# Reordering the opening loads of a four-layer image network on one core: statistics first, small loads on the sync queue, later loads moved into later stages

## The chip, the cores and the metric

The kernel runs on one core of a Trainium2 chip. Its time is device microseconds from launch to end, as the median of several runs. The profiler records one further execution; its rows are in microseconds from the start of the span. Engines are named as in the profile: PE is TensorE, DVE is VectorE, ACT is ScalarE, POOL is GpSimd, SP is SyncE, the sync engine. A name with a q behind it (SPq, ACTq) is that engine's instruction queue, where DMAs are issued.

## The reference

Four images of 128 channels and 32x32 points pass four layers. The change touches the entry of the first layer and the loading of what the third needs.

```python
# layer 0: attention over the 1024 points of each image
h = group_norm(x, 8 groups, gn_gamma, gn_beta)          # statistics over 16 channels x 1024 points
q, k, v = split(einsum('oc,bchw->bohw', qkv_w, h) + qkv_b)
attn = softmax(q k^T / sqrt(32))                        # 4 heads of 32
x = x + proj_w (attn v) + proj_b
# layer 1: attention over a 5x5 window of each point, 8 heads; layer 2 (attn): linear attention over channels
# layer 2 (ffn): eight experts, all of them used, with batch norms between
w = softmax(mean_b(x) @ Wr + br)
h = relu(bn(x @ W1[e] + b1)); h = relu(bn(h @ W2[e] + b2)); y = sum_e w[e] * (h @ Wo[e] + bo)
# layer 3: global and local attention, then a graph attention over 524288 edges that chooses 2 of 4 experts
```

## The kernel before, in words

All four images stay in SBUF as k.x_cm (128 channels x 4 x 1024). The program is a row of stages; each is a block in which every engine has its own instruction list, and the engines meet at its end.

**The opening** is the function begin. It holds the loads of nearly all parameters and the normalisation and the query, key and value products of image 0:

- SP issues image 0, then the list `straight`: w_kv, w_o2, the three weights of the mixtures (m1, m2, mo, 512 KB each, in rows of 512 bytes), small ones, six `wide` and five `gat` vectors, each spread from DRAM to all 128 partitions, and images 1 to 3. Behind these 25 loads it stores the parts of the queries and keys to DRAM (Opening.store, L975), waits for that, and issues the first half of the loads that bring them back as stacks (start_stacks, L600).
- ACT issues two pressing weights (qkv and projection), then 24 rows of a parameter table (L412), then ten more weights into `raw` (L404). Later it issues the other half of the stacks.
- PE turns the pressing weights (turn(0)), then the table, when all its rows are in (turn(1), the entry None of `order`), averages the moments over a group's channels (L923), and runs six products (L937, L940). Then it waits for every load and turns the rest of `raw`.
- DVE fills ones (L441), copies turned weights and parameter columns out of PSUM (L439), takes statistics and normalises (Opening.normalise, L907 to L919), subtracts the rounded parts (L967, L970), and then works out small constants and the bounds for the edge lists (make_bounds, L3162 on).
- POOL makes constant matrices (make_constants), fills memory, and lists indices for make_bounds.

A float32 query or key is split in three bfloat16 parts. The parts go to DRAM and come back as stacks, six DMAs of 256 KB on each of the two queues; the attention's score products read them (L691).

**After the opening** a loop runs over images 0 to 2, and image 3 follows. For each image there is a dense attention stage (dense_attention). Beside it, EdgeSplit has SP load a piece of the edge list (L2894) and store its results (L2940 on). Then come the stages of the local attention. Its first stage also holds the next image's Opening: the same normalisation and products, and in the stage after it the stacks are loaded. linear_attentions, mixture_weights and batch_normed_mixtures follow; the last reads m1, m2 and mo (L1692, L1705).

Of the kernel before, what the change touches and what calls it, by code (L numbers as in the profile page):

```python
# [9 lines left out]
ALU = mybir.AluOpType  # L10
# [3 lines left out]
P = 128  # L14
B, IMG = 4, 32
# [266 lines left out]
def begin(nc, k, w, parts, pad):  # L282

    with ExitStack() as c:
# [23 lines left out]
        for name in ("L0_conv_qkv_w", "L0_conv_proj_w", "L1_conv_w_out", "L3_attn_g_in_w", "L3_attn_g_out_w",  # L308
# [9 lines left out]
                    (k.m1[:], w["L2_ffn_W1"].rearrange("e d h -> d e h")),  # L318
                    (k.m2[:], w["L2_ffn_W2"].rearrange("e d h -> d e h")),
                    (k.mo[:], w["L2_ffn_Wo"].rearrange("e d h -> d e h")),  # L320
# [17 lines left out]
        order = [0, None] + list(range(1, len(groups)))  # L338
# [11 lines left out]
        def _(pool):  # L350
# [6 lines left out]
            nc.gpsimd.memset(k.stacks[STACK:STACK + 3, 1, 0:3], 1.0).then_inc(v_cleared, 1)  # L357
            pool.wait_ge(v_cleared, 3)
# [3 lines left out]
            make_constants(nc, k, link, False)  # L362

        @block.sync
        def _(sp):
            sp.dma_start(*images[0]).then_inc(image_in, 16)
            for out, in_ in straight:
                sp.dma_start(out, in_).then_inc(loaded, 16)
            opened.store(sp)
            start_stacks(sp, k, 32, 0)  # L370
            sp.wait_ge(loaded, 16 * n_loads)

        @block.tensor
        def _(pe):
            def turn(i):
# [3 lines left out]
                for t, tile in enumerate([table[:]] if j is None else groups[j][0]):  # L379
                    last = nc.tensor.transpose(bank_of(i)[:, t * P:(t + 1) * P], tile, k.ident[:])  # L380
# [5 lines left out]
            pe.wait_ge(rows_in, 16 * len(rows))  # L386
# [8 lines left out]
        def carry_turned(i):  # L395
            j = order[i]
            out = k.cols[:].unsqueeze(1) if j is None else groups[j][1]
# [3 lines left out]
        def _(act):  # L401
            def load(i):
                first, source = sum(n_tiles[:i]), sources[i]
                return act.dma_start(raw[:, first:first + n_tiles[i], :].rearrange(  # L404
                    "p (r q) n -> p r q n", q=source.shape[1] // P), source.rearrange("(r p) (q n) -> p r q n", p=P, n=P))

            for i in range(PRESSING):
                load(i).then_inc(pressing_in, 16)
# [9 lines left out]
            for j in range(2):  # L418
                v = C_MOE + E1 * (4 + 5 * j)
                nc.scalar.activation(k.bn[:, j, 0, :], k.cols[:, v:v + E1], ACT.Sqrt,  # L420
                                     bias=k.eps[:, 1:2]).then_inc(scaled, 1)
# [8 lines left out]
            opened.carry_off(act, 5)  # L430
            start_stacks(act, k, 32, 1)

        @block.vector
        def _(dve):
# [6 lines left out]
            nc.vector.memset(k.stacks[STACK:STACK + 3, 1, 3:8], 1.0)  # L441
# [11 lines left out]

            w_kv = k.w_kv[:].rearrange("p (g d) -> p g d", d=32)
# [12 lines left out]
            dve.wait_ge(scaled, 2)  # L467
# [8 lines left out]
            make_bounds(nc, k, dve, link, whole, listed)  # L476

# [112 lines left out]

def start_stacks(queue, k, hd, j):
# [18 lines left out]
def dense_attention(nc, k, hd, o_cm, bias, w_out, finish, beside=None):  # L610
# [3120 lines left out]
```

## Time and profile before

| | |
|---|---|
| median of 3 runs | 2409.27 us (2408.57 to 2413.84) |
| the profiled execution | 2417.09 us, span 2415.4 us |
| PE busy | 1921.4 us, 80% of the span |
| DVE busy | 1585.7 us, 66% |
| ACT busy | 1043.1 us, 43% |
| POOL busy | 697.7 us, 29% |
| mean granted clock of PE | 0.87 of full |
| first product of the first attention | 57.82 us from the span's start |

The shares are means over the whole span. The change works on the first 58 us, so the timeline, the waits and the DMA queues of that part are read, and not the shares.

### The profile page before, as it was taken

The numbers are of one execution on the slowest core, as the hardware profiler recorded it, in microseconds if no ns is written. First come the engines' busy times: TensorE is split into PE (matmuls) and PEld (weight loads), VectorE is DVE, ScalarE is ACT, GpSimd is POOL, SyncE is SP. The second block draws the span as 40 slices with busy tenths as digits, with TensorE's granted clock in tenths as the row PEclk, the third lists the DMA queues.
The fourth block names the chain that finished last, engine by engine and source line by source line (L and its number), as shares of the span: only waits on it lengthen the run. The fifth ranks groups of instructions, "written<-read, shape, count | busy, mean of one in ns | idle before, by whom it ended". The sixth has DMA issues, their size and how long they took to land. (4 is left out here: it accounts for less than half of the span.)

```text
span 2415.4 us, 27152 instructions
## 1 busy us (share of the span) xinstructions
PE 1921.4 (80%) x9142; PEld 905.3 (37%) x9142; DVE 1585.7 (66%) x3703; ACT 1043.1 (43%) x1734; POOL 697.7 (29%) x679
## 2 busy tenths in 40 slices
PE   2976886888599756679986888878888987997894
PEld 1323422333243223546652222322322323784554
DVE  4787777868686865655745576566566564654877
ACT  1433142233304215535542667656656564114464
POOL 3303600630171031014442212322313213025740
PEclk8987998889689878879996999988989987768987
DMA  7003100300130000021002111001101000005100
GB/s 199 1 21 71 32 2 26 78 17 20 32 72 1 21 8 1 1 88 36 1 29 67 42 32 39 29 25 32 44 16 37 18 3 17 1 1 112 10 6 36
DMA packets 54679, 79.91 MB, mean 33 GB/s; under 512 B 16865, under 2 KB 27735, under 8 KB 54304
## 3 DMA queue, kind: packets, MB, share of 16 engines
q1 hardware_dynamic: 44806, 69.14, 9.8%
q10 hardware_dynamic: 6426, 7.99, 1.5%
q0 software_dynamic: 3328, 1.28, 1.2%
q8 instruction: 63, 1.03, 0.2%
q14 instruction: 56, 0.46, 0.1%
HBM read 49.84 MB, written 24.68 MB: 31 GB/s over the span
## 5 line engine op out<-in xcount | busy, mean ns | idle before, releaser
L2475 DVE TENSOR_REDUCE f_half_max<-f_ring 128x1 f32<-128x512 f32 x512 | 334.1, 684 | 276.0 <-PE f_ring L2138 275.2
L2358 ACT ACTIVATE f_probs<-f_ST 128x512 f32<-128x512 f32 x512 | 293.0, 597 | 210.9 <-PE f_ST L2165 206.6
L2138 PE MATMUL f_ring<-f_stacks 96*128 96x512 bf16 x512 | 207.4, 406 | 52.8 <-DVE f_half_max L2475 25.9
L809 DVE TENSOR_REDUCE att_half_max<-att_ring 128x1 f32<-128x512 f32 x256 | 162.6, 684 | 82.4 <-PE att_ring L691 81.2
L2165 PE MATMUL f_ST<-f_stacks 99*128 99x512 bf16 x512 | 204.5, 405 | 11.6 <-ACT f_probs L2358 11.6
L792 ACT ACTIVATE att_probs<-att_ST 128x1024 f32<-128x1024 f32 x128 | 129.4, 1024 | 153.3 <-PE att_ST L716 153.1
L2182 PE MATMUL f_O<-f_probs,f_v_ext 128*32 128x512 f32 x1024 | 154.1, 677 | 0.0
L2138 PEld LDWEIGHTS f_ring<-f_stacks 96*128 96x128 bf16 x512 | 50.6, 99 | 247.9 <-DVE f_half_max L2475 151.7
L716 PE MATMUL att_ST<-stacks 96*128 96x512 bf16 (+1 forms) x512 | 137.5, 397 | 0.0
L734 PE MATMUL att_O<-att_probs,v_ext 128*64 128x512 f32 x512 | 131.4, 639 | 6.6 <-DVE att_den L828 6.6
L1279 DVE TENSOR_TENSOR loc_weighed<-loc_wide,l_pad 128x512 f32<-128x512 f32 x200 | 124.6, 683 | 18.1 <-PE loc_wide L1233 13.3
L1725 ACT ACTIVATE bm_h<-bm_ps,bn 128x512 f32<-128x512 f32 x128 | 99.6, 778 | 78.2 <-PE bm_ps L1692 72.9
L691 PE MATMUL att_ring<-stacks 96*128 96x512 bf16 x256 | 94.5, 423 | 42.1 <-DMA stacks<-parts_dram 23.6
L1748 POOL TENSOR_TENSOR bm_h<-bm_h,bm_mix 128x512 f32<-128x512 f32 x64 | 81.7, 1299 | 159.8 <-ACT bm_h L1725 87.8
L3211 POOL DMA_INDIRECT ti_row<-features,slot_from x104 | 106.8, 1027 | 49.5 <-issue 49.5
L1261 POOL TENSOR_TENSOR loc_partial<-loc_partial,loc_weighed 128x512 f32<-128x512 f32 x88 | 110.1, 1273 | 13.9 <-DVE loc_weighed L1279 10.5
L1090 POOL MEMSET loc_padded<- 104x1296 f32 x4 | 4.7, 1179 | 375.7 <-POOLq L43 375.7
L1239 PE MATMUL loc_acc<-loc_weighed,turned 128*128 128x512 f32 x208 | 110.2, 614 | 0.3
L2046 PE MATMUL f_ring<-f_hot 128*64 128x64 bf16 x1024 | 90.7, 366 | 7.9 <-DVE f_hot L2493 7.9
L2046 PEld LDWEIGHTS f_ring<-f_hot 128*64 128x64 bf16 x1024 | 87.2, 275 | 23.1 <-issue 13.3
L2493 DVE TENSOR_SCALAR f_hot<-f_xn 128x256 bf16<-128x256 bf16 x512 | 72.3, 219 | 34.9 <-issue 20.1
L2746 PE MATMUL gm_ps<-xn_cm,x 128*128 128x512 f32 x128 | 65.2, 637 | 21.7 <-ACT turned L2810 11.6
(597 smaller groups left out, 3702.5 us busy)
## 6 DMA issues: line engine op xcount, KB each, us to landing
f_stacks<-f_parts SPq DMA_DIRECT2D x192, 64.0 KB, 2.2
parts_dram<-l_parts SPq DMA_DIRECT2D x8, 768.0 KB, 3.6
stacks<-parts_dram SPq DMA_DIRECT2D x24, 256.0 KB, 9.4
stacks<-parts_dram ACTq DMA_DIRECT2D x24, 256.0 KB, 10.4
f_parts<-f_parts SPq DMA_DIRECT2D x8, 768.0 KB, 3.6
es_raw<-L_ffn_edge_index SPq DMA_DIRECT2D x8, 512.0 KB, 5.3
bm_mix<-mix SPq DMA_DIRECT2D x8, 512.0 KB, 9.3
xn_cm<-x SPq DMA_DIRECT2D x4, 512.0 KB, 3.5
```

What stands on the lines that cost most here:

```text
L716: last = nc.tensor.matmul(ST[:, s % 2, n * BANK:(n + 1) * BANK], k.stacks[0:rows, 1, per * h + j, m * P:(m + 1) * P], k.stacks[0:rows, 0, ...
L734: last = nc.tensor.matmul(O[at:at + width, :], k.v_ext[:, m, h, :], probs[:, s % probs_ring, n * BANK:(n + 1) * BANK], start=(m == 0), sto ...
L792: nc.scalar.activation(probs[:, s % probs_ring, :], ST[:, s % 2, :], ACT.Exp).then_inc(probs_ready, 1)
L809: nc.vector.tensor_reduce(half_max[:, h % 2, t, n:n + 1], ring[:, i % RING], AX.X, ALU.max, negate=True).then_inc(reduced, 1)
L1239: nc.tensor.matmul(acc[:, n], w_out, weighed[:, (i - LAG) % RING], start=(j == 0), stop=False).then_inc(summed, 1)
L1279: nc.vector.tensor_tensor(o_, a, v, ALU.mult).then_inc(weighed_ready, 1)
L2046: last = nc.tensor.matmul(bank[64 * a:64 * a + 64, 0:64], low, high, start=(start and m == ms[0]), stop=(stop and m == ms[-1]), tile_posit ...
L2138: nc.tensor.matmul(ring[:, i % RING], f.stacks[0:STACK, 0, at, t * P:(t + 1) * P], f.stacks[0:STACK, 1, at, n * BANK:(n + 1) * BANK], star ...
L2165: nc.tensor.matmul(ST[:, i % HALVES], f.stacks[0:STACK + 3, 1, h % HEADS, m * P:(m + 1) * P], f.stacks[0:STACK + 3, 0, h % HEADS, n * BANK ...
L2182: last = nc.tensor.matmul(O[at:at + 32, :], f.v_ext[:, h // HEADS % 2, m, h % HEADS, :], f.probs[:, s % PROBS, n * BANK:(n + 1) * BANK], s ...
L2358: nc.scalar.activation(f.probs[:, s % PROBS, n * BANK:(n + 1) * BANK], ST[:, i % HALVES], ACT.Exp).then_inc(probs_ready, 1)
L2475: nc.vector.tensor_reduce(f.half_max[:, h % 2, t, n:n + 1], ring[:, i % RING], AX.X, ALU.max, negate=True).then_inc(reduced, 1)
```

## The change

- Image 0 is still SP's first load. DVE takes its statistics (now a method of their own, Opening.collect) before it copies anything. In the loop's local attention collect and normalise stand one behind the other, as before.
- The parameter table is filled in two parts. Five rows (`near`: the group norm's scale and shift, the query/key/value bias, the projection's bias, layer 1's bias) stay on ACT's queue and are turned first. The other 19 rows (`far`) move to SP's queue and are turned with the remaining weights.
- Ten weight loads into `raw` move from ACT's queue to SP's, between the far rows and `straight`.
- m1, m2 and mo leave the opening; SP loads them in linear_attentions with a semaphore of their own, for which PE waits at the start of batch_normed_mixtures.
- Images 1 to 3 leave the opening; each is loaded in the dense stage of the image before it, behind the edge loads, and SP waits for it at the end of that stage.
- ACT runs a square root on one column as soon as the first constants are there. The roots for the batch norms move from ahead of the first product's copy to the end of ACT's list, ahead of its half of the stacks, and wait for the far columns.
- make_bounds moves from the end of DVE's list to between normalise and subtract.
- The ones rows of k.stacks are filled by one POOL instruction of 8192 columns at the end of POOL's list, and no longer by DVE (5120 columns) and POOL (3072 columns, ahead of the index lists).

```diff
-        images = [(k.x_cm[:, b], w["x"][b].rearrange("c h w -> c (h w)")) for b in range(B)]
-        straight += images[1:]
-        PRESSING = 2
-        n_loads = len(straight) + len(sources) - PRESSING
+        PRESSING, NEAR = 2, 5
+        near, far = rows[:NEAR], rows[NEAR:]
+        n_loads = len(straight) + len(far) + len(sources) - PRESSING
...
         def _(sp):
-            sp.dma_start(*images[0]).then_inc(image_in, 16)
+            sp.dma_start(k.x_cm[:, 0, :], image(w, 0)).then_inc(image_in, 16)
+            sp.wait_ge(cleared, 1)
+            for r, a in far:
+                load_row(sp, r, a).then_inc(loaded, 16)
+            for i in range(PRESSING, len(sources)):
+                load(sp, i).then_inc(loaded, 16)
             for out, in_ in straight:
                 sp.dma_start(out, in_).then_inc(loaded, 16)
             opened.store(sp)
...
             turn(0)
-            pe.wait_ge(rows_in, 16 * len(rows))
+            pe.wait_ge(rows_in, 16 * NEAR)
             turn(1)
...
-            for r, a in rows:
-                v = as_rows(a)
-                act.dma_start(table[r:r + v.shape[0], :], v).then_inc(rows_in, 16)
-            for i in range(PRESSING, len(sources)):
-                load(i).then_inc(loaded, 16)
+            for r, a in near:
+                load_row(act, r, a).then_inc(rows_in, 16)
             act.wait_ge(made, FIRST_CONSTANTS)
+            nc.scalar.activation(centre[:, 0:1], k.eps[:, 0:1], ACT.Sqrt).then_inc(scaled, 1)
             opened.root(act)
...
-            nc.vector.memset(k.stacks[STACK:STACK + 3, 1, 3:8], 1.0)
+            dve.wait_ge(image_in, 16)
+            opened.collect(link)
             carry_off(0)
             carry_off(1)
             dve.wait_ge(off, 2)
             link(nc.vector.tensor_scalar(k.qb[:, 0:1], k.cols[:, C_QKV_B:C_QKV_B + 1], 32 ** -0.5, None, ALU.mult))
-            dve.wait_ge(image_in, 16)
             opened.normalise(dve, link)
+            make_bounds(nc, k, dve, link, whole, listed)
             opened.subtract(dve, nc.vector)
...
+            act.wait_ge(off, 3)
+            for j in range(2):
+                v = C_MOE + E1 * (4 + 5 * j)
+                nc.scalar.activation(k.bn[:, j, 0, :], k.cols[:, v:v + E1], ACT.Sqrt,
+                                     bias=k.eps[:, 1:2]).then_inc(scaled, 1)
             start_stacks(act, k, 32, 1)
...
             def _(sp):
                 beside.load(sp, edges_loaded)
+                if next_image is not None:
+                    sp.dma_start(*next_image).then_inc(image_in, 16)
                 beside.store(sp, edges_folded, edges_stored)
+                if next_image is not None:
+                    sp.wait_ge(image_in, 16)
...
+        @block.sync
+        def _(sp):
+            for out, name in ((k.m1[:], "W1"), (k.m2[:], "W2"), (k.mo[:], "Wo")):
+                sp.dma_start(out, w[f"L2_ffn_{name}"].rearrange("e d h -> d e h")).then_inc(k.mixtures_in, 16)
...
+            pe.wait_ge(k.mixtures_in, 48)
             for x in range(runs + LAG):
```

## Rows read from the trace of the kernel before

**Rows 1.** Waits from 0 to 75 us: engine, line, released by: us, times, longest.

```profile
PE att_ring L691 <- DMA stacks<-parts_dram: 23.6, 1, 23.6
...
PE ps_w L380 <- DMA table<-L_attn_gn_b: 7.9, 1, 7.9
```

**Rows 2.** Stretches: length, busy PE, PEld, DVE, ACT, POOL, clock, DMA share, GB/s.

```profile
25.00:30.00 5.00, 4.42 (x10) 1.51 (x9) 1.07 (x1) 3.52 (x5) 0.00 (x0) 1.00 0.68 275
...
50.00:55.00 5.00, 0.00 (x0) 0.00 (x0) 0.00 (x0) 0.00 (x0) 0.00 (x0) 0.50 1.08 218
```

**Rows 3.** Timeline: start, us, engine, line, operation; up to the normalised image.

```profile
5.92 1.08 PE L380 MATMUL ps_w<-ident,raw 128*128 128x128 f32 x4 [5.92 <-DMA raw<-L_conv_proj_w]
...
15.92 1.42 DVE L907 BATCH_NORM_STATS2 op_stats<-xn_cm 128x6 f32<-128x512 f32 x2
...
17.62 0.52 DVE L909 SCALAR_TENSOR_TENSOR op_s<-op_s 128x1 f32<-128x1 f32 x1
...
18.82 0.16 DVE L911 COPY op_s<-op_ps 128x2 f32<-128x2 f32 x1 [0.68 <-PE op_ps L923]
...
19.01 0.83 DVE L912 TENSOR_TENSOR op_s<-op_s 128x1 f32<-128x1 f32 x1
...
20.12 1.28 ACT L928 ACT_TABLE_LOAD   x1 [20.12 <-DVE op_s L913]
...
21.74 0.16 DVE L915 RECIPROCAL op_s<-op_s 128x1 f32<-128x1 f32 x1 [1.71 <-ACT op_s L928]
...
22.52 0.81 DVE L919 TENSOR_SCALAR b_h<-xn_cm,op_s 128x1024 f32<-128x1024 f32 x1
```

**Rows 4.** Timeline, from the normalised image to the first attention product.

```profile
28.93 1.22 DVE L967 TENSOR_TENSOR b_qk<-b_qk,l_parts 128x1024 f32<-128x1024 f32 x1 [5.60 <-ACT l_parts L960]
...
33.86 1.50 SPq L975 DMA_DIRECT2D parts_dram<-l_parts  x2
...
39.51 3.03 SPq L600 DMA_DIRECT2D stacks<-parts_dram  x6
...
57.82 0.59 PE L691 MATMUL att_ring<-stacks 96*128 96x512 bf16 x1 [23.64 <-DMA stacks<-parts_dram]
```

**Rows 5.** Timeline, issues of loads on the two queues in the opening.

```profile
3.32 0.27 ACTq L412 DMA_DIRECT2D table<-L_conv_b_out  x1
...
9.67 0.27 ACTq L412 DMA_DIRECT2D table<-L_attn_gn_b  x1
...
13.46 3.31 SPq L368 DMA_DIRECT2D gat<-L_ffn_ln_gamma  x1
...
17.86 1.55 ACTq L404 DMA_DIRECT2D raw<-L_attn_w_qkv  x1
...
19.95 3.08 SPq L368 DMA_DIRECT2D xn_cm<-x  x3
```

**Rows 6.** DMA queues, 12 to 20 us: packets, MB, share; q1 SP's, q10 ACT's.

```profile
q10 hardware_dynamic: 1400, 0.80, 38.8%
q1 hardware_dynamic: 863, 0.36, 22.2%
```

**Rows 7.** Timeline, POOL; then durations of line L1118, ns min/median/max.

```profile
6.40 2.66 POOL L357 MEMSET stacks<- 3x3072 bf16 x1
...
18.99 2.83 POOL L224 TENSOR_SCALAR_AFFINE_SELECT spread<-spread 60x640 bf16<-60x640 bf16 x3
...
172.96 1.18 POOL L1090 MEMSET loc_padded<- 104x1296 f32 x1 [91.39 <-POOLq L43]
...
L1118 DVE TENSOR_TENSOR loc_prod<-l_pad x104: 680/684/693, 172.9 to 844.0; 128x512 f32<-128x512 f32 x104
```

**Rows 8.** Timeline, first and last of make_bounds; then SP's longest wait, 60-860 us.

```profile
43.70 0.06 DVE L3164 MEMSET left<- 128x3 f32 x1
...
46.96 0.48 DVE L3177 MEMSET gat_num<- 128x512 f32 x1 [0.17 <-DVE gat_den L3177]
...
SPq L2940 <- DVE es_count L2920: 342.1, 4, 87.2
```

More of the change, by code:

```diff
@@ L362, in _, with load_row, load @@
             make_constants(nc, k, link, False)
+            nc.gpsimd.memset(k.stacks[STACK:STACK + 3, 1], 1.0).then_inc(v_cleared, 1)
+        def load_row(queue, r, a):
+            v = as_rows(a)
+            return queue.dma_start(table[r:r + v.shape[0], :], v)
+        def load(queue, i):
+            first, source = sum(n_tiles[:i]), sources[i]
+            return queue.dma_start(raw[:, first:first + n_tiles[i], :].rearrange(
+                "p (r q) n -> p r q n", q=source.shape[1] // P), source.rearrange("(r p) (q n) -> p r q n", p=P, n=P))
         @block.sync
         def _(sp):
-            sp.dma_start(*images[0]).then_inc(image_in, 16)
+            sp.dma_start(k.x_cm[:, 0, :], image(w, 0)).then_inc(image_in, 16)
[4 more added lines that the diff above has]
+                load(sp, i).then_inc(loaded, 16)
             for out, in_ in straight:
@@ L378, in turn @@
                     pe.wait_ge(off, i - 5)
-                for t, tile in enumerate([table[:]] if j is None else groups[j][0]):
-                    last = nc.tensor.transpose(bank_of(i)[:, t * P:(t + 1) * P], tile, k.ident[:])
+                if j == "near":
+                    last = nc.tensor.transpose(bank_of(i)[:, 0:C_MOE], table[0:C_MOE, :], k.ident[0:C_MOE, 0:C_MOE])
+                else:
+                    for t, tile in enumerate([table[:]] if j == "far" else groups[j][0]):
+                        last = nc.tensor.transpose(bank_of(i)[:, t * P:(t + 1) * P], tile, k.ident[:])
                 last.then_inc(turned, 1)
@@ L396, in carry_turned @@
             j = order[i]
-            out = k.cols[:].unsqueeze(1) if j is None else groups[j][1]
+            if j in columns:
+                return k.cols[:, columns[j]], bank_of(i)[:, columns[j]]
+            out = groups[j][1]
             return out, bank_of(i)[:, 0:out.shape[1] * P].rearrange("p (k n) -> p k n", n=P)
@@ L401, in _ @@
         def _(act):
[L402 to L405, printed above, removed]
             for i in range(PRESSING):
-                load(i).then_inc(pressing_in, 16)
+                load(act, i).then_inc(pressing_in, 16)
             act.wait_ge(cleared, 1)
-            for r, a in rows:
-                v = as_rows(a)
-                act.dma_start(table[r:r + v.shape[0], :], v).then_inc(rows_in, 16)
-            for i in range(PRESSING, len(sources)):
-                load(i).then_inc(loaded, 16)
+            for r, a in near:
+                load_row(act, r, a).then_inc(rows_in, 16)
             act.wait_ge(made, FIRST_CONSTANTS)
+            nc.scalar.activation(centre[:, 0:1], k.eps[:, 0:1], ACT.Sqrt).then_inc(scaled, 1)
             opened.root(act)
             act.wait_ge(off, 2)
[L418 to L421, printed above, removed]
             for j in range(2):
@@ L452, in _ @@
             dve.wait_ge(loaded, 16 * n_loads)
+            dve.wait_ge(scaled, 3)
             w_kv = k.w_kv[:].rearrange("p (g d) -> p g d", d=32)
@@ L588, with image @@
 AHEAD = 2
+def image(w, b):
+    return w["x"][b].rearrange("c h w -> c (h w)")
 def start_stacks(queue, k, hd, j):
@@ L607, in exercise, with dense_attention @@
                      stop=True)
-def dense_attention(nc, k, hd, o_cm, bias, w_out, finish, beside=None):
+def dense_attention(nc, k, hd, o_cm, bias, w_out, finish, beside=None, next_image=None):
     heads = P // hd
@@ L1127, in _ @@
                 if opened is not None:
+                    opened.collect(link)
                     opened.normalise(dve, link)
```

33 lines of the change are left out of this document (15 added, 18 removed).

## The prediction

> **What bounds the kernel now.** The change touches the opening of the program, so I read only what stands between its start and the first product of the first attention. The list of waits of the first 75 us comes first: TensorE waits 23.6 us there for the stacks to come back from DRAM, and before that 7.9 us for the last of the 24 parameter rows [rows 1]. In the table by stretches neither it nor VectorE, ScalarE or GpSimd does anything from 50 to 55 us; only the DMA engines are at work [rows 2]. So the end of the opening is the landing of the stacks, and what sets it is the time at which they can be issued.
>
> The timeline gives the chain that leads there. The projection weights were in and turned at 5.92. VectorE takes the statistics of image 0 only at 15.92, since in its program they stand behind the copy of the parameter columns, which waits for all 24 rows. The moments end at 18.14, the group means are read at 18.82, the variance is ready at 20.04, then ScalarE loads its table (1.28 us, from 20.12), the reciprocal starts at 21.74 and the normalised image ends at 23.33 [rows 3]. From there the six products, roundings and subtractions run to the stores of the parts, issued at 33.86 and by 35.36; the stacks are issued at 39.51 and the first product runs at 57.82 [rows 4]. That last 18.3 us is 3 MB through 16 DMA engines, and the change does not touch it.
>
> **The change, part by part.** *Statistics first.* They now wait for image 0 alone. Its landing has no row. The projection weights on the other queue, the nearest, were issued from 1.32 and could be turned at 5.92 [rows 3], while image 0 and the mixture weights moved; image 0 is issued at 0.81, and the same 4.5 us give 5.3. As it is eight times the size, up to 7 is possible; the statistics would then end at 9.2 and the gain shrink by 1.2. The statistics take what they took, 15.92 to 18.14, 2.22 us: moments at 7.5. The five near rows are ACT's 3rd to 7th loads, out by 3.59 [rows 5]; with the projections' 4.5 us they are in at 8.1, with less queue ahead rather near 6.6, and I take 7.0. TensorE turns them and averages behind that, and VectorE meanwhile copies the first bank (0.69 us as in the copies of the same shape, an estimate by the 512-column rate of the statistics, 0.71 each), the seven columns and the scaled bias: together about 1.2 us. So the means are read at about 8.7 (18.82 before).
>
> *The rest of the normalisation.* 18.82 to 20.04 stays 1.22 us. The table load of 1.28 us now happens behind ACT's five row loads, at about 4 to 5 us, where ACT had nothing else: from 20.04 to the reciprocal at 21.74 were 1.70 us, now 0.42. The reciprocal to the end of the normalised image stays 1.59. Sum: 8.7 + 1.22 + 0.42 + 1.59 = 11.9 against 23.33: **11.4 us earlier**.
>
> *Products to stores.* Nothing is taken out. The bounds are now made between the normalisation and the first subtraction. They took 43.70 to 47.44, 3.7 us [rows 8], and VectorE was idle 5.6 us there (23.33 to 28.93), waiting for ACT's rounding; the cover is 1.9 us longer than the work, and both index lists come earlier than before, since 2.66 us of fill no longer stand ahead of them on GpSimd [rows 7]. Cost nothing; were the cover gone, 3.7 us. The stores would so be wanted at 22.5 and 23.6.
>
> *GpSimd and the fill.* The fills of the ones rows (4.3 us on VectorE, 2.66 us on GpSimd for 3072 columns) become one of 8192 columns at the end of GpSimd's constants: 8192/3072 x 2.66 = 7.1 us. The last large selections ended at 21.8 and the small ones some 2 us later; 2.66 us earlier, that puts the fill at about 21.4 to 28.5. It lies beside the last subtractions. The trace shows VectorE's tiny product of two SBUF inputs at 19.01 taking 0.83 us beside a selection of GpSimd, against 0.16 us for the one-column reciprocal at 21.74 [rows 3, 7], but the products beside GpSimd's fill of the padding (L1090, begun at 172.96) take 680 to 693 ns, the ones that start with it too [rows 7]. So the fill costs nothing, and a selection ahead of a subtraction up to 0.9 us once; I take 0.
>
> The Trainium skill (SBUF — State Buffer, SBUF: two separate sides) says that VectorE and GpSimd share a port pair as an exclusive lock held for a whole instruction, for two-input VectorE operations only against GpSimd operations that read SBUF. The trace agrees on both counts (0.83 us beside a selection, 693 ns at most beside a fill); were a fill to hold the lock as well, the last subtractions would end with it at 28.5 instead of 23.6, and 4.9 us would be lost.
>
> *The sync queue.* It now issues 48 loads ahead of the stores: image 0, 19 far rows, 10 weights, 18 others; before 25 (3 images and 3 mixture weights leave it, 29 of ACT's come to it). ACT's 19 far rows ran from 3.59 to 9.94, 0.33 each, and six larger ones in a row on an undisturbed sync queue 3.03, 0.50 each [rows 4, 5]. Low bound: 0.81 + 0.45 + 19 x 0.33 + 28 x 0.50 = 21.5. High bound by ACT's own mean with its stall in it: 29 loads from 3.59 to 19.41, 0.545 each, so 0.81 + 48 x 0.545 = 27.0. Between them I take 23.8: the long stall at 13.46 on this queue came with the 1.5 MB of mixture weights and ACT's loads in flight beside it, which the change removes. The first store goes at 23.8, the second at 24.2, 0.6 after it was wanted.
>
> *What lies in the queue ahead of the stores.* The eleven loads spread to all partitions stand last. While such loads were the first queue's work, 12 to 20 us, it moved 863 packets in 8 us and ACT's queue 1400 [rows 6]. With the completions I count 144 packets a load, 1584 in all. At 863/8 = 108 per us they take 14.7 us from about 16.5 on, to 31.2; at both queues' 283 per us 5.6 us, to 22.1. The first would delay the stores' data by 7 us, the second not at all. ACT's queue is now empty, so the second is nearer; I put 1.0 us for it.
>
> The Trainium skill (DMA: Bandwidth & Descriptors, Issuing engines are not separate DMA queues) says that issuing from several engines saves only the time of issue, as all transfers run on the same engines. By that rule, moving 29 loads to one queue costs issue time alone and no bandwidth, which would put the gain at 10.8 instead of 9.8 us.
>
> *Images 1 to 3.* One load of 0.45 us of issue in each of three dense stages, behind the edge loads; the sync engine then waits up to 87 us for VectorE anyway [rows 8], and the image is needed in the next stage. Nothing; nor below, since in the opening they were issued last. *Mixture weights.* Three loads at the start of the linear attentions, where the sync engine has no work, and first needed in the stage after the next; nothing. *Roots of the batch norms, far columns, w_kv, and the rest:* ACT now waits for the far columns before it may issue its half of the stacks. They wait for all loads, which lie ahead of the stores in the queue, so they come before the stores have landed: nothing. VectorE's remaining constants follow the loads; with the bounds behind them they ended at 47.44, 10.4 us ahead of the first product, and they keep that lead or nearly.
>
> **Sum.** 11.4 - 0.6 - 1.0 = **9.8 us**. The profiled execution took 2417.1 us (span 2415.4), so it would come to 2407.3; it was 7.8 us above the median of 2409.3, and against that the forecast is **2399.5 us**.
>
> **Rivals.** (1) *The spread loads hold the stores.* They drain at 108 packets per us to 31.2, and the stores land 4.1 us later as now, at 35.3: the stacks go at 35.5, gain 4.0, 2405.3. For it: 108 per us was measured while backlog stood on both queues. Against: ACT's 1400 packets ran at the same time. (2) *The sync queue stalls as ACT's did*: free at 27.0, the second store 3.8 late, gain 7.6, 2401.7. (3) *Slower.* The sync engine goes on at its own mean of the opening. Its 25 loads took 0.81 to 23.03 [rows 5], 0.89 each; 48 take 42.7 and it is free at 43.5. The stores go by 44.3, the stacks at 48.5, 9.0 later than now: 2418.3. It decides from 0.70 us a load on ((34.5 - 0.8)/48). Against it: the costly ones were 1536 KB of short rows that are gone. (4) *The products run at TensorE's lower level.* The granted clock is 0.50, the 1.2 GHz level, from 50 to 55 us with TensorE idle, and 1.00 from 25 to 30 us in the products [rows 2]. The 5.6 us from 23.33 to 28.93 are products and the copies behind them; at the lower level they could be as much again: gain 4.2, 2405.1, not to be told from no change. Against: TensorE had waited 7.9 us for the rows [rows 1] ahead of those products, and they still had 1.00; now it waits some 4 us. (5) *The change does not do what it says*: the statistics wait as long as before, for the rows land late again. The last row, issued by 9.94, was in only at 14.9 (TensorE's first turn ended at 7.0, and it waited 7.9) [rows 1, 3, 5]; five us from 3.59 would be 8.6, and cost 1.0.
>
> **How the numbers follow.** Forecast with rivals 2 and 5 in it, gain 7.6 to 11.4: 0.66. Rival 1 and what lies between it and the forecast, 4.0 to 7.6: 0.20, most of it still over the 0.2% (4.8 us) that a measurement of this kernel can tell. Rival 4 or a like loss: 0.07, within 0.2%. Rival 3: 0.07. Faster: 0.66 + 0.14 = 0.80; same: 0.06 + 0.07 = 0.13; slower 0.07. The range goes from a gain of 12.5 (the two waits for GpSimd's selections, 0.36 and 0.67 us, gone as well) to rival 1: 2397 to 2405.5.
>
> **What would show it.** The statistics start near 5.3 and the normalised image ends near 12; the first store is issued near 24, the stacks near 30, the first attention product runs near 48. A gap between the second subtraction and the first store shows the sync queue; a longer time than 4.1 us from stores to stacks shows the spread loads; a clock of 0.5 from 12 to 20 us shows rival 4. The dense, linear and mixture stages should keep their lengths; one that grows would make the prediction wrong in a place that I put at nothing.

## The result, and the profile after

| | before | after |
|---|---|---|
| median | 2413.19 us (9 runs, 2406.12 to 2420.56) | 2401.00 us (9 runs, 2390.42 to 2408.41) |
| ratio of the runs | | 0.9948, 95% interval 0.9926 to 0.9969 |
| span of the profiled execution | 2415.4 us | 2398.5 us |
| first product of the first attention | 57.82 us | 47.94 us |

The kernel is 0.5% faster. 0.9948 of 2413.19 is 12.5 us less, with an interval from 7.5 to 17.9; the forecast was 9.8 us less.

Timeline of the kernel after, the chain up to the normalised image; start, us, engine, line, operation. These answer to [rows 3].

```profile
3.74 1.28 ACT L423 ACT_TABLE_LOAD   x1 [3.74 <-issue]
...
4.19 1.42 DVE L923 BATCH_NORM_STATS2 op_stats<-xn_cm 128x6 f32<-128x512 f32 x2 [4.19 <-DMA xn_cm<-x]
...
7.00 0.27 PE L390 MATMUL ps_w<-ident,table 7*128 7x7 f32 x1 [0.70 <-DMA table<-L_conv_b_out]
...
7.90 0.16 DVE L932 COPY op_s<-op_ps 128x2 f32<-128x2 f32 x1 [0.24 <-PE op_ps L944]
...
8.48 0.29 ACT L949 ACTIVATE op_s<-op_s,eps 128x1 f32<-128x1 f32 x1 [3.24 <-DVE op_s L934]
...
9.62 0.81 DVE L940 TENSOR_SCALAR b_h<-xn_cm,op_s 128x1024 f32<-128x1024 f32 x1
```

The statistics start at 4.19 and not at 15.92, the five near rows (the parameter rows that the normalisation and the first biases need) are turned at 7.00, and the normalised image ends at 10.43 in place of 23.33: 12.9 us earlier.

The same timeline, further on; these answer to [rows 4].

```profile
15.79 1.23 DVE L988 TENSOR_TENSOR b_qk<-b_qk,l_parts 128x1024 f32<-128x1024 f32 x1 [1.65 <-ACT l_parts L981]
...
16.58 3.91 POOL L224 TENSOR_SCALAR_AFFINE_SELECT spread<-spread 60x640 bf16<-60x640 bf16 x3
...
17.96 1.82 DVE L988 TENSOR_TENSOR b_qk<-b_qk,l_parts 128x1024 f32<-128x1024 f32 x1 [0.95 <-ACT l_parts L981]
...
19.70 2.99 DVE L991 TENSOR_TENSOR l_parts<-b_qk,l_parts 128x1024 bf16<-128x1024 f32 x2
19.73 0.43 SPq L378 DMA_DIRECT2D gat<-L_ffn_att_dst  x1
...
21.58 1.51 SPq L996 DMA_DIRECT2D parts_dram<-l_parts  x2
...
25.64 0.48 PE L393 MATMUL ps_w<-ident,table 128*128 128x128 f32 x1 [7.19 <-DMA gat<-L_ffn_att_dst]
...
29.42 3.02 SPq L613 DMA_DIRECT2D stacks<-parts_dram  x6
...
47.94 0.58 PE L704 MATMUL att_ring<-stacks 96*128 96x512 bf16 x1 [17.35 <-DMA stacks<-parts_dram]
```

Of the 12.9 us, 0.6 go between the image and the last subtraction, which ends at 22.69 where it ended at 34.97 (12.3 earlier). The later subtractions take 1.82 and 2.99 us where they took 1.23 and 2.36, 1.2 more together; half of that is hidden, as the products were 0.3 us shorter and the last pair had to wait for ScalarE in any case. The first store goes at 21.58, 12.3 earlier as well; the sync engine was free at 20.16. Then 7.8 us pass to the stacks, 5.65 before, and 2.2 of the 12.3 are gone. From the stacks to the first product it is 18.5 us, 18.3 before. What is left at 47.94 is 9.9 us.

The waits of the first 65 us, which answer to [rows 1]; engine, line, released by: us, times, longest.

```profile
PE att_ring L704 <- DMA stacks<-parts_dram: 17.4, 1, 17.4
...
PE ps_w L393 <- DMA gat<-L_ffn_att_dst: 7.2, 1, 7.2
```

TensorE still waits longest for the stacks. Its 7.2 us for the last spread load stand beside the chain: it turns the later weights there. And the sync engine's longest wait in the later stages, of [rows 8], with an image load now ahead of it:

```profile
SPq L2968 <- DVE es_count L2948: 344.2, 4, 95.7
```

The span is 16.9 us shorter, 7.0 more than the opening gave. The tables by stretches show where; columns as in [rows 2]. First the kernel before: its first dense attention and what follows up to the mixtures and to the end.

```profile
58.00:193.50 135.50, 113.58 (x472) 42.11 (x471) 108.88 (x212) 44.87 (x54) 22.60 (x9) 0.94 0.03 11
193.50:1060.40 866.90, 660.39 (x2569) 300.98 (x2570) 619.30 (x1183) 278.97 (x413) 219.90 (x139) 0.84 0.10 27
1060.40:2415.40 1355.00, 1134.91 (x6050) 554.50 (x6049) 831.74 (x2245) 708.47 (x1254) 435.34 (x485) 0.89 0.12 32
```

The kernel after, the same stretches:

```profile
48.00:192.10 144.10, 120.07 (x472) 44.27 (x472) 111.61 (x212) 44.80 (x53) 22.59 (x9) 0.88 0.04 14
192.10:1050.30 858.20, 645.52 (x2569) 295.50 (x2570) 617.71 (x1183) 278.76 (x413) 220.58 (x139) 0.86 0.12 30
1050.30:2398.50 1348.20, 1128.20 (x6050) 553.12 (x6049) 831.36 (x2245) 707.69 (x1254) 435.96 (x485) 0.89 0.12 32
```

And one further execution of the kernel after (the control below), its first dense attention:

```profile
46.00:183.70 137.70, 117.19 (x472) 43.07 (x471) 108.46 (x212) 44.80 (x53) 22.58 (x9) 0.91 0.04 14
```

The same work takes 135.5, 144.1 or 137.7 us at a granted clock of 0.94, 0.88 or 0.91, and the two last are one program. So the length of this stage goes with the clock that the execution was granted, by up to 8.6 us here. In the two single traces the middle stretch is 8.7 us shorter, at 0.86 in place of 0.84, and the last 6.8 us shorter, at 0.89 in both to two digits; no work was taken out of either, and one trace of each kernel can't say what made them shorter. In the opening the granted clock was 1.00 in both kernels while the products ran (10.4 to 16 us after, 23.3 to 29 before), so its gain has none of that in it: 9.9 us in the first trace and 12.0 in the control. The kernel before was traced only once; how far its 57.82 would move is not known. That is why the runs below are read at the first product, and whole times only with intervals.

### The profile page after: what moved, and what is told of

It is laid out like the page before. It is cut to its first block and busy times, and to the rows that moved or that the text cites. A ratio compares the mean times of both kernels' runs of the same rounds, so it can differ in the third digit from the quotient of the medians.

```text
span 2398.5 us, 27163 instructions
## 1 busy us (share of the span) xinstructions
PE 1908.0 (80%) x9143; PEld 902.6 (38%) x9143; DVE 1582.9 (66%) x3703; ACT 1042.4 (43%) x1735; POOL 705.3 (29%) x679
## 3 DMA queue, kind: packets, MB, share of 16 engines
q0 software_dynamic: 3328, 1.28, 1.1%
```

## The experiments

Each run is told by its points in the opening. Single whole times are left out, since they move by more than the experiments do.

| run | normalised image ends | last subtraction ends | first store | stacks issued | first product |
|---|---|---|---|---|---|
| before | 23.33 | 34.97 | 33.86 | 39.51 | 57.82 |
| after | 10.43 | 22.69 | 21.58 | 29.42 | 47.94 |
| control (after again) | 10.43 | 23.08 | 21.97 | 27.61 | 45.85 |
| late_only | 24.37 | 36.81 | 35.70 | 41.35 | 59.93 |
| loads_back | 10.43 | 23.07 | 27.89 | 38.68 | 57.09 |
| stats_behind | 12.67 | 24.40 | 23.29 | 28.93 | 46.77 |
| rows_all | 18.63 | 31.00 | 29.89 | 35.90 | 53.76 |
| small_on_act | 20.30 | 32.54 | 31.43 | 37.44 | 55.36 |
| late_table | 11.77 | 23.85 | 22.66 | 28.32 | 47.19 |
| spread_on_act | 10.43 | 23.08 | 21.96 | 27.99 | 45.98 |
| distinct_rows | 10.62 | 23.27 | 22.16 | 27.81 | 46.00 |
| fill_under | 10.62 | 22.33 | 21.22 | 27.49 | 45.73 |
| both | 10.44 | 22.13 | 21.03 | 27.05 | 44.95 |
| both_rotated | 10.43 | 22.14 | 21.03 | 27.04 | 43.79 |

Theory A, mine: the gain comes from the order of the loads and of the chain. Theory B: it comes from 3 MB less traffic in the opening.

**The late loads alone.** The kernel before, with the images and the mixtures' weights moved as in the change, and nothing else.

```diff
-                    (k.m1[:], w["L2_ffn_W1"].rearrange("e d h -> d e h")),
-                    (k.m2[:], w["L2_ffn_W2"].rearrange("e d h -> d e h")),
-                    (k.mo[:], w["L2_ffn_Wo"].rearrange("e d h -> d e h")),
...
-        straight += images[1:]
```

> The kernel before with one part of the change alone: images 1 to 3 and the mixtures' weights are loaded in the later stages; rows, weights, statistics, fills and bounds stay where they were. Theory A (the gain comes from the order: statistics ahead of the rows, five rows ahead of the rest, an early table load): the last row lands a little earlier, near 12 us in place of 14.9, and the first attention product runs 2 to 3 us earlier, at 55 to 56. Theory B (the gain comes from 3 MB less traffic in the opening): it runs near 48 to 50.

Measured: 59.93, 2.1 us later than before. B falls, and A had the size and the sign wrong: it expected 55 to 56. The last of the 24 rows lands later, not earlier; in the waits of its first 20 us and in its timeline:

```profile
PE ps_w L375 <- DMA table<-L_attn_gn_b: 9.4, 1, 9.4
```

```profile
4.20 0.35 SPq L363 DMA_DIRECT2D wide<-L_attn_gn_g  x1
...
9.02 0.43 SPq L363 DMA_DIRECT2D gat<-L_ffn_att_dst  x1
...
16.56 0.47 PE L375 MATMUL ps_w<-ident,table 128*128 128x128 f32 x1 [9.45 <-DMA table<-L_attn_gn_b]
```

Nothing stalls the sync engine now, so the eleven spread loads are issued from 4.20 to 9.45 in place of 10.11 to 19.91, beside ACT's rows, and the rows come in at 16.56 in place of 14.89. My reason for the rows' late landing, the queue full of mixture weights, is at least not the whole of it. That the early spread loads are what held the rows is an inference from one trace; no run separates it.

**The loads back.** The changed kernel with the same loads in the opening again.

```diff
+                    (k.m1[:], w["L2_ffn_W1"].rearrange("e d h -> d e h")),
+                    (k.m2[:], w["L2_ffn_W2"].rearrange("e d h -> d e h")),
+                    (k.mo[:], w["L2_ffn_Wo"].rearrange("e d h -> d e h")),
...
+        straight += [(k.x_cm[:, b], image(w, b)) for b in range(1, B)]
...
-            finish_attention(nc, k, b, x, edge_index, (k.x_cm[:, b + 1, :], image(w, b + 1)))
+            finish_attention(nc, k, b, x, edge_index)
```

> The changed kernel with images 1 to 3 and the mixtures' weights back in the opening, where they stood in the list. Theory A: the normalised image still ends at 10.4 to 11.5, but 54 loads stand ahead of the stores on the sync queue, the free time of the sync engine goes from 20.2 to 28 or more and 3 MB more lie ahead of the stores; at 300 GB/s that is 10 us, stacks near 39, first product near 57. Theory B: the near rows and image 0 land late again and the normalised image ends at 15 or later.

Measured: as A had it. The normalised image ends at 10.43 as in the control, but the sync queue is free only at 27.85, and the store and the stacks follow. Against the control the stacks are 11.1 us late: 5.9 are the later issue of the first store (27.89 against 21.97), and 5.15 the time from there to the stacks (10.79 us against 5.64), as the loads ahead were still landing.

```profile
26.04 1.81 SPq L382 DMA_DIRECT2D xn_cm<-x  x3
27.89 1.69 SPq L1000 DMA_DIRECT2D parts_dram<-l_parts  x2
34.92 0.48 PE L397 MATMUL ps_w<-ident,table 128*128 128x128 f32 x1 [16.10 <-DMA xn_cm<-x]
38.68 3.05 SPq L617 DMA_DIRECT2D stacks<-parts_dram  x6
```

So each half needs the other. The late loads alone lose 2.1 us and the new order without them gains 0.7 (57.09 against 57.82), in one trace each, and two traces of the changed kernel differ by 2.1; together they gain 9.9 to 12.0.

**Statistics behind the columns.**

```diff
-            dve.wait_ge(image_in, 16)
-            opened.collect(link)
             carry_off(0)
...
+            dve.wait_ge(image_in, 16)
+            opened.collect(link)
             opened.normalise(dve, link)
```

> The changed kernel with the statistics of image 0 behind the copies of the near columns again. The near rows are in at 7.0, so the normalised image ends 1.7 us later, near 12.1. If the chain of normalisation, products and subtractions decides (theory chain), the stacks are issued at 31.1 and the first product runs at 49.6. If the spread loads ahead of the stores in the sync queue decide (theory queue: the last of them landed at 25.6 and the stores' data ran behind it), the stacks stay within 0.5 us of 29.4.

Measured: the image ends at 12.67, 2.2 us later, and the first product runs at 46.77: 1.2 us earlier than in the first trace of the changed kernel and 0.9 later than in the control. What came first in the change's list is worth 2.2 us at the normalised image and 1.3 at the last subtraction (24.40 against 23.08), where the later subtractions no longer meet GpSimd's selections (1.22 and 2.38 us), and at the first product no more than two executions of one kernel differ. The stacks at 28.93 lie within the 0.5 us of theory queue, but the last spread load was in at 23.70, and from the first store to the stacks it took 5.64 us, so here nothing held the stores and the chain decided. Two effects had met within 0.5 us, and the run can't tell them apart alone.

**All rows before the columns.** The statistics stay first.

```diff
-        PRESSING, NEAR = 2, 5
+        PRESSING, NEAR = 2, 24
...
-                if j == "near":
-                    last = nc.tensor.transpose(bank_of(i)[:, 0:C_MOE], table[0:C_MOE, :], k.ident[0:C_MOE, 0:C_MOE])
...
+                for t, tile in enumerate([table[:]] if j in columns else groups[j][0]):
```

> The changed kernel with all 24 rows on ACT's queue and all needed before the columns are copied, as before; the statistics stay first. The rows are issued by 9.9 and land near 11.5, so the normalised image ends near 15 (10.4 now), 4.5 us later. Theory chain: first product at 52.4. Theory queue: the sync queue has 19 loads less, its spread loads are done some 6 us earlier, and the stores land as quickly as before (4.1 us), so the first product runs near 50.3.

Measured, in its timeline:

```profile
9.92 1.28 ACT L420 ACT_TABLE_LOAD   x1 [9.92 <-issue]
...
13.57 0.47 PE L390 MATMUL ps_w<-ident,table 128*128 128x128 f32 x1 [6.94 <-DMA table<-L_attn_gn_b]
...
17.32 1.31 DVE L937 TENSOR_SCALAR b_h<-xn_cm,op_s 128x1024 f32<-128x1024 f32 x1
```

The image ends at 18.63, 8.2 us later and not 4.5, and the first product runs at 53.76, 7.9 later than in the control. The rows were turned at 13.57, 6.7 us later than the control's five (6.90). The other 1.5 us are VectorE operations that now run beside GpSimd's selections: two one-column ones take 0.72 and 0.76 us in place of 0.16 and 0.19, and the last one 1.31 in place of 0.81. ACT's table load at 9.92 came early enough. This run changes both the wait list and the queue of the 19 rows. The next one keeps the short list with the rows on ACT's queue, and there the near rows are in at 7.53: it is the list that brings the wait down. The chain decided, as 8.2 us at the image are still 7.9 at the first product.

**The small loads on ACT.**

```diff
-            sp.wait_ge(cleared, 1)
-            for r, a in far:
-                load_row(sp, r, a).then_inc(loaded, 16)
-            for i in range(PRESSING, len(sources)):
-                load(sp, i).then_inc(loaded, 16)
...
+            for r, a in far:
+                load_row(act, r, a).then_inc(loaded, 16)
+            for i in range(PRESSING, len(sources)):
+                load(act, i).then_inc(loaded, 16)
```

> The changed kernel with the 19 far rows and the ten weights issued by ACT again, behind the five near rows; everything else as changed. Theory issue (moving the loads to the sync queue matters as ACT's own list stands behind its issues): ACT is busy issuing until about 17, its square root of the variance waits for that in place of 8.5, the normalised image ends near 19 in place of 10.4 and the first product runs near 53. Theory traffic (it only matters what goes ahead of the near rows and the stores): the normalised image ends within 1 us of 10.4.

Measured, in its timeline:

```profile
7.53 0.27 PE L385 MATMUL ps_w<-ident,table 7*128 7x7 f32 x1 [0.38 <-DMA table<-L_conv_b_out]
...
15.67 0.86 ACTq L366 DMA_DIRECT2D raw<-L_attn_w_qkv  x1
...
16.56 1.28 ACT L422 ACT_TABLE_LOAD   x1 [16.56 <-issue]
...
19.49 0.81 DVE L939 TENSOR_SCALAR b_h<-xn_cm,op_s 128x1024 f32<-128x1024 f32 x1
```

The near rows are in at 7.53, but ACT issues until 16.53. Then it loads its table and takes the root of the variance at 17.96, so that the image ends at 20.30, 9.9 us later than in the control and 1.3 later than theory issue had it; the first product runs at 55.36, 9.5 us later than in the control. Theory issue holds. ACT, with 29 more DMAs to issue, is not free for the one-column operation that the chain waits for. The effects of this run and of rows_all overlap: 9.9 and 8.2 us at the image are more together than the 12.9 that the whole change gave there.

**No early root.**

```diff
-            nc.scalar.activation(centre[:, 0:1], k.eps[:, 0:1], ACT.Sqrt).then_inc(scaled, 1)
```

> The changed kernel without the early square root, so that ScalarE loads its table when the variance is ready. The chain gets 1.3 us longer: normalised image at 11.7, second store issued near 24.8, behind the landing of the spread loads (23.7 in the control). First product 1.3 us later than the control's 45.85 if the chain decides, at 47.1; unchanged if the spread loads do.

Measured: the image ends 1.34 us later than in the control (11.77), the first store goes only 0.7 later, as the last subtractions no longer meet GpSimd's selections (2.42 us in place of 2.99), and the first product is at 47.19, 1.3 later. That this is again the 1.3 of the table load is in part chance: 0.7 us are the chain, and 0.6 lie between the stacks and the first product (18.87 us, 18.24 in the control), a time that moves between 17.8 and 18.9 in these traces.

**The control, the spread loads on the other queue, and other rows for them.**

> The changed kernel itself once more, on the chip and in the hour of the three runs beside it, to see how far the points of its opening move from one execution to the next. Expected: stacks issued at 29.4 and first product at 47.9 within 0.5 us, as in its first trace. If instead the landing of the spread loads varies by itself (the last at 25.6 in the first trace, at 23.7 in the run with the statistics behind), it moves by up to 2 us here too.

```diff
...
+            for out, in_ in spread_w:
+                act.dma_start(out, in_).then_inc(loaded, 16)
             opened.root(act)
+            for out, in_ in spread_g:
+                act.dma_start(out, in_).then_inc(loaded, 16)
```

> The changed kernel with the eleven spread loads on ACT's queue (six behind the five near rows and the early root, five behind the variance's root), so that nothing slow lies ahead of the stores in the sync queue. Theory queue (the spread loads hold the stores' data behind them): the time from the first store's issue to the stacks' issue falls from 7.8 us to the 5.6 of the kernel before, the stacks go at 27.2 to 27.5 and the first product runs at 45.6 to 46. Rival (what delays the stores is shared by both queues, as the engines are the same): it stays near 7.8 us and the first product near 47.9.

```diff
-        straight += [(k.wide[:, i, :], w[name].partition_broadcast(P)) for i, name in enumerate(
+        straight += [(k.wide[:, i, :], w["L3_attn_g_out_w"]) for i, name in enumerate(
...
-        straight += [(k.gat[:, i, :], w[name].partition_broadcast(P)) for i, name in enumerate(
+        straight += [(k.gat[:, i, :], w["L3_ffn_W_gat"]) for i, name in enumerate(
...
```

> The changed kernel with the eleven spread loads reading 128 different rows of DRAM of the same size (512 or 64 bytes) in place of one row 128 times; the normalisations and gates of the last layer get other numbers and the output differs. Theory same row (the loads are slow as all 16 engines read one short row): the sync queue moves about 290 packets per us from 16 to 20 us, the rate of their issue, in place of 165, they are in by 22.5, and the first product runs near 46. Theory short rows (slow for their size alone): 165 packets per us, the last in at 24 to 25.6, first product 47 to 48.

The kernel of distinct_rows reads other tensors into the last layer's parameters, so it computes other numbers there; only its opening is read here.

The control moved by 2.1 us at the first product. Its stores even go 0.4 us later; what moved is the landing of the spread loads. Its timeline, beside 25.64 and 29.42 above:

```profile
21.97 1.51 SPq L996 DMA_DIRECT2D parts_dram<-l_parts  x2
23.71 0.48 PE L393 MATMUL ps_w<-ident,table 128*128 128x128 f32 x1 [4.89 <-DMA gat<-L_ffn_att_dst]
...
27.61 3.05 SPq L613 DMA_DIRECT2D stacks<-parts_dram  x6
```

From the first store to the stacks it takes 5.64 us here and 7.84 in the first trace, where the spread loads were in at 25.6. The sync queue from 22 to 24 us, packets, MB, share of 16 engines, first in the first trace, then in the control:

```profile
q1 hardware_dynamic: 368, 0.05, 21.7%
```

```profile
q1 hardware_dynamic: 741, 0.42, 69.3%
```

The first store was issued at 21.58 and 21.97, each store has 768 KB, and in the first trace next to nothing of it had moved by 24: the small packets of the spread loads still came first (the queue moved 190 packets from 20 to 22, against 373 in the control), with the engines busy for a fifth of the time. So the stores' data did run behind the spread loads there, by some 2 us. Why they came in late in one execution and not in the other stays open.

Taking them out of the way changes nothing against the control, which had no such delay: on ACT's queue 27.99 for the stacks, with other rows 27.81. With them on ACT's queue the time from store to stacks was 6.03 us and not the 5.6 that theory queue expected; wherever all loads were in before the store went, it was between 5.65 and 6.03 (before, late_only and distinct_rows at the one end, rows_all, small_on_act, both and both_rotated at the other), and why it is the one or the other is not known. Theory queue is right for the first trace, and worth 0 to 2.2 us; that the move to ACT's queue would have saved that execution its 2.2 us was not seen.

What makes them slow is told by the third run. The DMA queues of the control from 16 to 20 us, packets, MB, share of 16 engines:

```profile
q1 hardware_dynamic: 667, 0.30, 29.9%
```

and with 128 different rows of the same size:

```profile
q1 hardware_dynamic: 1281, 0.43, 40.6%
```

167 packets per us against 320, near what the issues at one each 0.47 us bring (144 packets each, 306 per us); the last was in by 21.51. Over 15 to 24 us the two queues moved nearly the same, 2256 and 2312 packets, so only the rate differs. So it is one short DRAM row read 128 times that is slow, not the shortness of the row. How such reads get in each other's way no run here shows.

**The fill under the subtractions.** GpSimd's 8192 columns ahead of the last selections.

```diff
         n = SPREAD * P // d
+        if d == 32:
+            fill()
         link(nc.gpsimd.memset(t[:], 0.0))
```

> The changed kernel with GpSimd's fill of 8192 columns moved ahead of the last large selections, to about 15.8 to 22.7 us, under VectorE's subtractions. Theory port (two-input operations of VectorE wait for a selection of GpSimd but not for a fill): the second subtraction takes 1.22 us in place of 1.82 and the last two 2.36 in place of 2.99, so the parts are ready about 1.2 us earlier; the first product stays at 47.9 if the spread loads decide, and comes 1.2 us earlier if the chain does. Theory clean lock (a fill holds the port too): a subtraction waits up to 5 us for the fill, and the stores go near 25.

```profile
16.00 6.92 POOL L359 MEMSET stacks<- 3x8192 bf16 x1
16.36 1.23 DVE L989 TENSOR_TENSOR b_qk<-b_qk,l_parts 128x1024 f32<-128x1024 f32 x1 [2.02 <-ACT l_parts L982]
...
18.54 1.23 DVE L989 TENSOR_TENSOR b_qk<-b_qk,l_parts 128x1024 f32<-128x1024 f32 x1 [0.95 <-ACT l_parts L982]
...
19.97 2.36 DVE L992 TENSOR_TENSOR l_parts<-b_qk,l_parts 128x1024 bf16<-128x1024 f32 x2 [0.20 <-ACT l_parts L982]
```

All four subtractions run under one fill of 6.92 us (of three partitions) and take 1.23, 1.23 and 2.36 for the last two; beside selections the second took 1.81 and the last two 2.99. These durations are what theory port expected, to 0.02 us. The Trainium skill's rule (SBUF — State Buffer, SBUF: two separate sides), that only a GpSimd operation that reads SBUF holds up a two-input operation of VectorE, is what these rows show. The parts are ready 0.75 us earlier than in the control, not 1.2, since the image ends 0.2 us later and part of the longer second subtraction was hidden behind ScalarE. The stacks go 0.12 earlier: from store to stacks it took 6.27 us. The spread loads were in only at 23.70, 2.5 us behind the first store, which may be why; against the longest time of the runs without them, 6.03, it is 0.24 us.

**Both repairs, and another order of the stacks.** The diffs of spread_on_act and fill_under together; both_rotated has this as well:

```diff
-        for r, part in enumerate(blocks[j]):
+        for r, part in (list(enumerate(blocks[j])) if j == 0 else list(enumerate(blocks[j]))[1:] + list(enumerate(blocks[j]))[:1]):
```

> The changed kernel with both repairs at once: the spread loads on ACT's queue and GpSimd's fill under the subtractions. Alone each moved the stacks by -0.1 to +0.4 us against the control's 27.6, as either the spread loads (the last in at 23.7) or the chain (second store issued by 23.5) was still late. Theory two bounds: together the stores go 0.75 us earlier, at 21.2 and by 22.7, nothing lies ahead of them, and the stacks go 5.65 us after the first store as before the change, at 26.9; first product near 45.0, 0.8 us ahead of the control. In the whole time that is under 0.1% against the changed kernel; against the kernel before 12 to 13 us less, ratio near 0.995.

> The same with ACT's half of the stacks in another order: for each slot the blocks of partitions 32 to 63, 64 to 95, 0 to 31, where the sync queue goes 0 to 31, 32 to 63, 64 to 95. From the stacks' issue to the first product 18.3 us pass in every run so far, 3 MB at some 200 GB/s, where stores of the same parts run at 380 to 420. Theory partitions (the two queues write the same 32 partitions at the same time and hinder each other): the landing takes 12 to 15 us, and the first product comes 3 to 6 us earlier, near 40 to 42. Theory short rows: the rate stays near 200 GB/s with any order, and the first product stays at 45.

Measured: both reaches the first product at 44.95, 0.9 us ahead of the control and as expected, if not quite by the steps: the store goes 0.9 us earlier and not 0.75, and 6.02 us pass from there to the stacks and not 5.65. both_rotated reaches it at 43.79. From the stacks' issue to the first product it is 16.75 us there, in place of 17.9 in both and 17.8 to 18.9 in the other runs of the changed kernel and its variants. That is less than the 3 to 6 us of theory partitions and more than the nothing of theory short rows, and it is one trace of each; if the two queues do hinder each other at the same partitions, it is worth about 1 us. It stays open. In whole times neither can be told from the changed kernel:

| kernel | median | ratio to the kernel before | 95% interval |
|---|---|---|---|
| after | 2401.00 us (9 runs) | 0.9948 | 0.9926 to 0.9969 |
| both | 2402.02 us (12 runs) | 0.9951 | 0.9932 to 0.9970 |
| both_rotated | 2401.35 us (12 runs) | 0.9952 | 0.9932 to 0.9972 |

The bounds were not put back to their old place. In every trace with them ahead of the subtractions 1.65 to 2.03 us of VectorE idle are left behind them, so they cost nothing where they are.

## Why the prediction was right, and where its steps missed

- *Normalised image at 11.9, 11.4 earlier*: it ends at 10.43, 12.9 earlier. Image 0 is in at 4.19, not 5.3, but that decides nothing, since the near rows are the later; these came at 7.00 as taken. The means are read at 7.90 in place of 8.7: VectorE copied the first bank while TensorE waited for the rows, so of my 1.2 us only the seven columns and the bias stood behind them. The other 0.7 us are the wait for GpSimd's selection at 19.01 in [rows 3] (0.83 us, now 0.16), which I had put into the range and not into the sum.
- *Statistics first* as the head of the gain: its place in the chain is worth 2.2 us, and the first product came no later without it than the two traces with it lie apart. The runs give the weight to two other steps, the five near rows (7.9 us) and the small loads off ACT (9.5 us); I had priced the first only with the statistics and the second not at all, but as a cost on the sync queue. The three overlap and don't add up.
- *Table load, 1.28 us*: 1.34 us at the image, as worked out.
- *Subtractions beside selections, at most 0.9 us once, taken as 0*: the second takes 1.82 and the last two 2.99 us, 0.6 longer each time. *The fill costs nothing*: right, but not for the place that I gave it. I had it beside the last subtractions, from 21.4; it ran from 23.45, behind their end at 22.69, as GpSimd's selections took longer beside VectorE too (3.91 and 1.65 us, 2.83 and 0.95 before). fill_under, with all four under it, shows that it would have cost nothing there either. *The bounds under ScalarE's rounding cost nothing*: right.
- *The sync queue free at 23.8*: free at 20.16, below my low bound of 21.5. 47 loads ran from 1.26 to 20.16, 0.40 each, with no stall. The 19 far rows took 0.32 each, near the 0.33 of that bound, but the other 28 took 0.46 and not 0.50; and going from there halfway to ACT's mean put in a stall that didn't come. Its 0.6 us of delay was 0. Rivals 2 and 3 fall with it: 0.40 a load is well under the 0.70 from which rival 3 decides.
- *1.0 us for the spread loads ahead of the stores*: 2.2 us in the first trace, 0 in the control. They ran at 165 packets per us while they were issued, from 16 to 20 us, and in the first trace at 95 from 20 to 22, below even the 108 of the bound; in the control the packets that were left came in faster. Rival 1 so holds as a mechanism, at 2.2 of its 7 us in the first trace and at nothing in the control.
- *The clock in the products* (rival 4): it didn't fall. The granted clock was 1.00 from 10.4 to 16 us, TensorE having waited 2.7 us ahead of them; the eight large ones took 5.37 us, 5.67 before and 6.03 in the control, all at 1.00.
- *Images 1 to 3 and the mixture weights cost nothing later*: from the first product to the first product of the local attention it took 117.7 us before and 119.5 in loads_back, both without an image load, and 118.9 to 121.4 in eleven of the twelve traces with it. The first trace has 126.6, at a clock of 0.88. So an image load costs at most 1 or 2 us there, no more than such traces differ. No wait for either load shows.

The sum came out right partly since errors cancelled. Against the forecast the normalised image gave 1.5 us more and the sync queue 0.6; from there to the last subtraction 0.6 were lost, the spread loads took 1.2 more than I had put and the stacks' landing 0.2: 9.8 + 1.5 + 0.6 - 0.6 - 1.2 - 0.2 = 9.9, the first product of the first trace. In the control the spread loads cost nothing and 1.0 us was lost from the image to the last subtraction: 12.9 - 1.0 + 0.1 for the stacks = 12.0. That 9.9 meets 9.8 to 0.1 us is therefore luck. The path and the waits at its end were as forecast; the sizes of four terms were off. The measured 12.5 us has an interval of 10 us and can't tell 9.9 from 12.

## What to carry to other kernels

Ask of every wait in an opening how many of the things it waits for its user needs, and cut the list; then ask which engine's own work stands behind its DMA issues, and give those to an engine that has no work. What is freed at one place has to be taken out of the queue at the next: here neither half of the change was worth more than 0.7 us alone. Look at what was issued ahead of a store on its queue: with six loads of 512 KB more there, the stacks waited 10.8 us for the stores in place of 5.6. And trace a kernel twice before you explain 2 us.

## What the runs showed of the hardware

- A load that spreads one short DRAM row over 128 partitions ran at 167 packets per us from 16 to 20 us; loads of the same size from 128 different rows ran at 320. Where they were issued early, beside 24 small loads on the other queue, those were in at 16.56 us in place of 14.89, with 3 MB less in flight (one trace each; not shown to be the cause).
- The landing of such loads moved by 2 us between two executions of the same program (25.64 and 23.71).
- A fill of GpSimd of 6.92 us, of three partitions, left four two-input operations of VectorE at 1.23 us each or less; beside GpSimd's selections the second took 0.6 us more and the last two together 0.6 more. The selections took longer as well, 3.91 us for three in place of 2.83.
- A store of 768 KB issued behind large loads on its queue landed late: 10.79 us from the first store to the stacks in loads_back, 5.64 in the control.
- The granted clock over the first dense attention was 0.94, 0.88 and 0.91 in three executions, two of them of one program, and its length 135.5, 144.1 and 137.7 us.
